# Bias folded into TensorE products, work moved between engines in norm and routing, and a finer last group

## What was changed

- The bias `bo` is written as three bf16 parts into partitions 0, 32 and 64 of `bo_rows` (zeros between), and for each group two matmuls of a column of ones with these 65 rows start the sums in `y_ps`; GpSimd's addition to the residual is gone.
- The normalisation of a group moves from VectorE to ScalarE (`Identity` with a scale of `rstd` and a bias of minus mean times `rstd`).
- The low half of expert 0 moves from GpSimd to VectorE, in three parts (`weight_low`): behind groups 5 and 7 and behind `place` of batch 2.
- The low half of expert 1 moves from VectorE behind the routing to GpSimd in the experts' stage, behind the second scatter.
- The counts of batch 2 stand ahead of the last logits, and `place` of batch 2 ahead of the last `shift`.
- The last group of the combine stage becomes three, of 2, 1 and 1 tiles.

```diff
@@ norm and routing, GpSimd
-            pool.wait_ge(const_in, 64)
-            for m in range(GROUPS):
-                loads = sum(len(place_rows(k % NCH)) for k in range(m + 1) if k % XB == m % XB)
-                pool.wait_ge(x_in[m % XB], 16 * loads)
-                nc.gpsimd.tensor_tensor(xres[:, m % XB], xres[:, m % XB],
-                                        bo[:, :].unsqueeze(1).to_broadcast([P, QT, C]), ALU.add).then_inc(biased, 1)
-                if 5 <= m:
-                    pool.wait_ge(split[0], m - 4)
-                    pool.sem_inc(passed, 1)
-                    last = nc.gpsimd.tensor_tensor(w["half"][:, 0, m - 5, 1, :], w["raw"][:, 0, m - 5, :],
-                                                   w["half"][:, 0, m - 5, 0, :], ALU.subtract)
-            last.then_inc(w["low"], 1)
@@ norm and routing, TensorE
                 if m < GROUPS:
+                    if m == 0:
+                        pe.wait_ge(bo_set, 3)
+                    else:
+                        pe.wait_ge(residual, m)
+
+                    for qt in range(0, QT, 2):
+                        nc.tensor.matmul(y_ps[:, qt:qt + 2, :], ones_b[0:BROWS, :],
+                                         bo_rows[0:BROWS, :].unsqueeze(1).to_broadcast([BROWS, 2, C]),
+                                         start=True, stop=False, skip_group_check=True)
                     pe.wait_ge(headsT_sb, m + 1)
-                    if m >= 1:
-                        pe.wait_ge(residual, m)
                     for qt in range(QT):
                         for ct in range(CT):
                             last = nc.tensor.matmul(y_ps[:, qt, :], headsT[:, m % 2, qt, ct, :], wo[:, ct, :],
-                                                    start=(ct == 0), stop=(ct == CT - 1))
+                                                    start=False, stop=(ct == CT - 1), skip_group_check=True)
...
+                    if r == GROUPS - 1:
+                        counts(BATCHES - 2)
                     pe.wait_ge(xT_sb, r + 1)
...
-            counts(BATCHES - 2)
             counts(BATCHES - 1)
@@ norm and routing, ScalarE
                     nc.scalar.activation(dev[:, (m - 1) % 2, :], agg[:, (m - 1) % 2, :, 1], ACT.Sqrt).then_inc(rooted, 1)
+                    act.wait_ge(scaled, m)
+                    for qt in range(QT):
+                        x = x1[:, (m - 1) * QT + qt, 0:C]
+                        last = nc.scalar.activation(x, x, ACT.Identity, bias=away[:, (m - 1) % 2, qt:qt + 1],
+                                                    scale=rstd[:, (m - 1) % 2, qt:qt + 1])
+                    last.then_inc(normed, 1)
@@ norm and routing, VectorE
                 link(V.reciprocal(rstd[:, par, :], dev[:, par, :]))
-                for qt in range(QT):
-                    t = m * QT + qt
-                    last = V.tensor_scalar(x1[:, t, 0:C], x1[:, t, 0:C], agg[:, par, qt, 0:1],
-                                           rstd[:, par, qt:qt + 1], ALU.subtract, ALU.mult)
-                last.then_inc(normed, 1)
+                V.scalar_tensor_tensor(out=away[:, par, :], in0=agg[:, par, :, 0], scalar=-1.0, in1=rstd[:, par, :],
+                                       op0=ALU.mult, op1=ALU.mult).then_inc(scaled, 1)
...
+            def weight_low(n):
+                dve.wait_ge(split[0], n + 1)
+                last = V.tensor_tensor(w["half"][:, 0, n, 1, :], w["raw"][:, 0, n, :], w["half"][:, 0, n, 0, :], ALU.subtract)
+                if n == 2:
+                    last.then_inc(w["low"], 1)
+
+            def bias_rows():
+                aside(V.memset(ones_b[:, :], 1.0))
+                link(V.memset(bo_rows[:, :], 0.0))
+                dve.wait_ge(bo_in, 16)
+                for k in range(3):
+                    at = slice(32 * k, 32 * k + 1)
+                    link(V.tensor_copy(bo_part[:, :], bo[:, :]))
+                    V.tensor_copy(bo_rows[at, :], bo_part[at, :]).then_inc(bo_set, 1)
+                    if k < 2:
+                        link(V.tensor_tensor(bo[:, :], bo[:, :], bo_part[:, :], ALU.subtract))
...
+                if m in (5, 7):
+                    weight_low((m - 5) // 2)
             choose(BATCHES - 2)
+            place(BATCHES - 2)
+            weight_low(2)
             shift(BATCHES - 1)
-            place(BATCHES - 2)
             choose(BATCHES - 1)
             place(BATCHES - 1)
...
-            weights_low(1)
             limits["DVE"] = load_bounds(dve, bounds)
@@ experts, GpSimd, behind the second scatter
+            pool.wait_ge(w_high, 2)
+            for n in range(3):
+                for at in PIECES:
+                    last = nc.gpsimd.tensor_tensor(wh[:, 1, n, 1, at], raw[:, 1, n, at], wh[:, 1, n, 0, at], ALU.subtract)
+            last.then_inc(w_low, 1)
@@ combine
+        GROUPS = [(m * QT, (m + 1) * QT) for m in range(B * NCH - 1)] + [(NT - 4, NT - 2), (NT - 2, NT - 1), (NT - 1, NT)]
-            for m in range(B * NCH):
-                tiles = range(m * QT, (m + 1) * QT)
-                some = slice(m * QT, (m + 1) * QT)
-                dve.wait_ge(higher_in[m], 16 * QT)
+            for m, (lo, hi) in enumerate(GROUPS):
+                tiles, some = range(lo, hi), slice(lo, hi)
+                dve.wait_ge(higher_in[m], 16 * (hi - lo))
```

More of the change, by code:

```diff
@@ L950, in stage_norm_route @@
         XB = 3
+        BROWS = 2 * 32 + 1
         BT = 2 * QT
@@ L956, in stage_norm_route @@
         bo = sb("bo", [P, C], F32)
+        bo_part = sb("bo_part", [P, C], BF16)
+        bo_rows = sb("bo_rows", [P, C], BF16)
+        ones_b = sb("ones_b", [P, P], BF16)
         ident = sb("identc", [P, P], F32)
@@ L963, in stage_norm_route @@
         rstd = sb("rstd", [P, 2, QT], F32)
+        away = sb("away", [P, 2, QT], F32)
         xnormT = sb("xnormT", [P, 2, QT, CT, P], F32)
@@ L1001, in stage_norm_route @@
         x_in = [sem(f"c_x_in{i}") for i in range(XB)]
-        biased = sem("c_biased")
+        bo_in = sem("c_bo_in")
+        bo_set = sem("c_bo_set")
         headsT_ps = sem("c_headsT_ps")
@@ L1009, in stage_norm_route @@
         rooted = sem("c_rooted")
+        scaled = sem("c_scaled")
         normed = sem("c_normed")
@@ L1024, in stage_norm_route @@
         split = [sem(f"c_split{i}") for i in range(2)]
-        passed = sem("c_passed")
         block = ctx.enter_context(nc.Block())
@@ L1038, in _ @@
             sp.dma_start(ident[:, :], d["c_ident"]).then_inc(const_in, 16)
+            sp.dma_start(bo[:, :], d["bo"].to_broadcast([P, C])).then_inc(bo_in, 16)
             sp.dma_start(wo[:, :, :], d["Wo"].rearrange("(t p) n -> p t n", p=P)).then_inc(const_in, 16)
-            sp.dma_start(bo[:, :], d["bo"].to_broadcast([P, C])).then_inc(const_in, 16)
             sp.dma_start(rw[:, :, :], d["rw"].rearrange("(t p) n -> p t n", p=P)).then_inc(const_in, 16)
@@ L1095, in counts @@
                 last.then_inc(counted, 1)
-            pe.wait_ge(const_in, 64)
+            pe.wait_ge(const_in, 48)
             for m in range(GROUPS + LAG):
@@ L1208, in statistics @@
                 dve.wait_ge(projected, m + 1)
-                dve.wait_ge(biased, m + 1)
+                loads = sum(len(place_rows(k % NCH)) for k in range(m + 1) if k % XB == m % XB)
+                dve.wait_ge(x_in[m % XB], 16 * loads)
                 V.tensor_tensor(x, y_ps[:, :, :], xres[:, m % XB], ALU.add).then_inc(residual, 1)
@@ L1277, in place @@
                 dve.wait_ge(ranked, j + 1)
[L1279 to L1286, removed]
+            def weight_low(n):
[13 more added lines that the diff above has]
+                        link(V.tensor_tensor(bo[:, :], bo[:, :], bo_part[:, :], ALU.subtract))
+            bias_rows()
             aside(V.memset(ones_h[:, :], 1.0))
@@ L1661, in stage_combine @@
         shift = sb("fshift", [P, NT], F32)
-        higher_in = [sem(f"f_higher_in{i}") for i in range(B * NCH)]
+        GROUPS = [(m * QT, (m + 1) * QT) for m in range(B * NCH - 1)] + [(NT - 4, NT - 2), (NT - 2, NT - 1), (NT - 1, NT)]
+        higher_in = [sem(f"f_higher_in{i}") for i in range(len(GROUPS))]
         summed = sem("f_summed")
@@ L1673, in _ @@
         def _(pool):
[L1675 to L1678, removed]
+            for m, (lo, hi) in enumerate(GROUPS):
+                for t in range(lo, hi):
+                    pool.indirect_dma_start(out=yb[:, t, :], out_offset=None, in_=g["ys"],
+                                            in_offset=bass.IndirectOffsetOnAxis(ap=slots[:, 1, t:t + 1], axis=0)
+                                            ).then_inc(higher_in[m], 16)
         @block.vector
         def _(dve):
-            for m in range(B * NCH):
-                tiles = range(m * QT, (m + 1) * QT)
-                some = slice(m * QT, (m + 1) * QT)
-                dve.wait_ge(higher_in[m], 16 * QT)
+            for m, (lo, hi) in enumerate(GROUPS):
+                tiles, some = range(lo, hi), slice(lo, hi)
+                dve.wait_ge(higher_in[m], 16 * (hi - lo))
```

(18 more changed lines are left out.)

## What the kernel has to compute

```python
# x: (2, 2048, 256); relative-position attention with 16 heads, then a mixture of 8 experts, top 2
x = _layernorm(x + attention(x) @ Wo + bo)           # norm 1
probs = softmax(x @ router_w.T)                       # routing, 4096 tokens, 8 experts
gates = top-2 of probs, the others zero
for e in range(8):
    y = gelu(x @ wg[e].T + bg[e]) * (x @ w1[e].T + b1[e])
    acc += (y @ w2[e].T + b2[e]) * gates[:, e]
x = _layernorm(x + acc)                               # norm 2
```

## Where the time went without the edit

| what | value |
|---|---|
| time, median of 3 runs | 2633.46 us (2626.4 to 2633.8) |
| the profiled execution, its own time | 2629.28 us |
| its span | 2627.5 us |
| granted clock of TensorE, mean | 0.95 |
| PE busy | 2395.5 us (91%) |
| DVE busy | 2054.3 us (78%) |
| ACT busy | 1485.5 us (57%) |
| POOL busy | 1001.9 us (38%) |

### One profiled run, no edit

The page is one execution under the profiler, slowest core; times in us unless marked ns, Lnnn a source line. Parts: engine busy times, 40 slices in busy tenths (PEclk is TensorE's granted clock), DMA queues, the critical chain, the costliest instruction groups (busy, mean ns, idle before and its releaser), DMA issues. The chain is left out here.

```text
span 2627.5 us, 59375 instructions
## 1 busy us (share of the span) xinstructions
PE 2395.5 (91%) x18088; PEld 1263.3 (48%) x18088; DVE 2054.3 (78%) x4521; ACT 1485.5 (57%) x2007; POOL 1001.9 (38%) x1205
## 2 busy tenths in 40 slices
PE   6769999999999999999999999999755999999990
PEld 3314333433343333333333343342554888888890
DVE  6678998998998998999899899994384566555554
ACT  4505666666666666666666676667432444444443
POOL 6703323432342234323422342243357333322274
PEclk9858999999999999999999999999877999999995
DMA  8763322132123122212222222210415222221154
GB/s 270 272 104 122 102 69 64 58 106 71 49 74 113 49 61 86 88 58 73 70 90 69 64 69 95 70 66 34 155 57 175 85 87 85 79 84 35 37 98 135
DMA packets 173474, 238.54 MB, mean 91 GB/s; under 512 B 37464, under 2 KB 138712, under 8 KB 171032
## 3 DMA queue, kind: packets, MB, share of 16 engines
q1 hardware_dynamic: 146760, 189.31, 23.0%
q10 hardware_dynamic: 17232, 28.84, 3.6%
q0 software_dynamic: 9216, 17.05, 2.6%
HBM read 114.77 MB, written 119.95 MB: 89 GB/s over the span
## 5 line engine op out<-in xcount | busy, mean ns | idle before, releaser
L828 DVE TENSOR_REDUCE part<-mx_ps 128x1 f32<-128x512 f32 (+1 forms) x2048 | 1240.3, 651 | 115.9 <-PE mx_ps L607 89.7
L772 ACT ACTIVATE prob<-sc_ps 128x1024 f32<-128x1024 f32 x1024 | 992.0, 1021 | 464.1 <-PE sc_ps L632 275.9
L607 PE MATMUL mx_ps<-kmax,qop 96*128 96x512 f16 (+3 forms) x2400 | 710.9, 349 | 30.2 <-DMA qop<-scratch_qk 26.2
L644 PE MATMUL acc<-prob,vals 128*32 128x512 f32 x4096 | 545.5, 605 | 6.0 <-POOL prob L894 6.0
L866 POOL TENSOR_SCALAR_AFFINE_SELECT prob<-prob 128x256 f32<-128x256 f32 x256 | 103.8, 406 | 1008.1 <-ACT prob L772 1008.1
L607 PEld LDWEIGHTS mx_ps<-kmax,qop 96*128 96x128 f16 x2400 | 210.0, 98 | 574.8 <-DVE part L828 331.2
L1495 PE MATMUL gu<-xh,half 128*128 128x256 f16 (+1 forms) x3744 | 392.1, 260 | 5.6 <-DVE xh L1603 5.6
L632 PE MATMUL sc_ps<-qop,kexp 97*128 97x512 f16 (+3 forms) x1280 | 360.3, 347 | 4.0 <-ACT joint L772 0.8
L1495 PEld LDWEIGHTS gu<-xh,half 128*128 128x128 f16 x3744 | 330.0, 98 | 43.3 <-issue 8.5
L629 PE MATMUL sc_ps<-qop,kexp 97*128 97x512 f16 (+3 forms) x1152 | 328.8, 349 | 1.7 <-ACT prob L772 1.1
L1621 DVE SCALAR_TENSOR_TENSOR hid<-gu,ball,act_out 128x256 f32<-128x256 f32 (+1 forms) x312 | 140.1, 449 | 221.7 <-ACT act_out L1548 218.6
(11 more groups left out here) (162 smaller groups left out, 2083.0 us busy)
## 6 DMA issues: line engine op xcount, KB each, us to landing
scratch_xs<-zero SPq DMA_DIRECT2D x32, 1056.0 KB, 4.6
scratch_ys<-zero SPq DMA_DIRECT2D x32, 1024.0 KB, 6.6
qop<-scratch_qk SPq DMA_DIRECT2D x480, 64.0 KB, 2.3
scratch_qk<-stg SPq DMA_DIRECT2D x16, 1028.0 KB, 4.3
raw<-in_w ACTq DMA_DIRECT2D x16, 1024.0 KB, 10.5
xin<-scratch_xs SPq DMA_DIRECT2D x41, 256.0 KB, 2.8
scratch_vs<-vst SPq DMA_DIRECT2D x16, 512.0 KB, 5.0
raw<-in_wg ACTq DMA_DIRECT2D x8, 1024.0 KB, 5.1
```

What stands on the lines that cost most here:

```text
L607: last = nc.tensor.matmul(bank[:, col:col + width], q(cls), kmax[0:NSPLIT, h, run[0] * P:run[0] * P + width], start=True, stop=True, skip_ ...
L644: last = nc.tensor.matmul(acc[32 * h:32 * h + 32, :], vals[:, key_block(c, step), h, :], prob[:, (2 * step + h // 2) % NP, h % 2, :], star ...
L772: nc.scalar.activation(into, sc_ps[:, pair, :, :], ACT.Exp, scale=SCALE).then_inc(exped, 1)
L828: nc.vector.reduce_max(into, mx_ps[:, pos % NM, 0:width], AX).then_inc(slot_free, 1)
```

## Expected

TensorE should set the pace but waits for VectorE. Terms 14 + 3 + 3 + 7 + 2 - 4 - 4 = 21 us, taken as 24 us, gave 2609 us, between 2599 and 2621.

## Timing with the edit

Run time stayed within half a per cent, down by 0.36%.

| what | before | after |
|---|---|---|
| median | 2633.78 us (20 executions, 2626.4 to 2636.9) | 2620.95 us (20 executions, 2612.85 to 2636.85) |
| ratio of the times | | 0.9964, 95% interval 0.9951 to 0.9977 |
| the profiled execution, its own time | 2629.28 us | 2616.81 us |
| its span | 2627.5 us | 2614.8 us |

The kernel became faster, by 0.36% in the ratio, 9.5 us of 2633.8; the medians differ by 12.8 us. The median hides the shape: of the 20 executions of the changed kernel 11 lie from 2612.9 to 2621.5 us and 9 from 2629.1 to 2636.9 us, with nothing between. The profiled one belongs to the shorter cluster.

A forecast was written before the change was run, and what follows sets the result against it.

The forecast's parts named there:

- the gap in the choice of experts: Norm and routing: TensorE idle 14.31 us while VectorE's small operations stretch beside GpSimd's splits; about 14 us expected back.
- the split that was to cost nothing: Experts' stage: GpSimd's added split, some 17 us, comes about 19 us before expert 1 begins, so costs nothing.
- The normalisation on ScalarE: Norm and routing: 2.07 us per group ahead of the logits' copy; with 2.3 us splits on VectorE, 4 us lost.
- The 3 us from the clock: Norm and routing: products right behind the gap ran near half clock; 3 us more expected back.
- The end of the stage: End of norm and routing: VectorE's splits, slowed scatters and GpSimd's idleness overlap; earlier slots and no split bring about 7 us.
- the earlier first sum: Start of norm and routing: the first sum waited for the biased residual; 3 us expected back.
- The bias products: Norm and routing: 16 bias products added, an estimated cost of 4 us.
- The combine stage: Last gather to last normalisation takes 6 us; a group of one tile shortens it, ScalarE still busy, so 2 us gained.
- The 3 us added at the end: Whole sum: 21 us raised to 24 us because the middle estimate of the gaps was called cautious.

## Looking back

### Why the prediction was wrong

The forecast was 24 us less, 2609 us. Measured were 9.5 us by the ratio and 12.8 us by the medians, 2620.95 us. The direction was right, and so was the largest term, the gap in the choice of experts; the size was not. The main cause is a stall that the change itself brought into part of the executions, and behind it, nearly as large, the price of normalising on ScalarE.

**The main cause: the split that was to cost nothing.** The change moved the low half of expert 1 to GpSimd, into the experts' stage, and the prediction said that it costs nothing because it ends some 19 us before expert 1 begins. It does end in time. But it is 24 operations on end, begun right behind the second scatter, at a moment when VectorE is about to copy the gates of a block. In part of the executions that copy, 128 partitions by two elements, then takes 14.7 us in place of 0.16 to 0.66, until the last split is done, and TensorE waits 11.7 us for VectorE. The executions fall in two clusters by it, the long ones some 15 us behind the short ones. All three long executions that were traced show it, two of them of the changed kernel as it is (2627.43 and 2630.57 us, the experts' stage at 591 us against 577). In the 20 executions of the result the nine long ones raise the mean by 6.8 us (2624.3 against 2617.5 for the short ones alone), of the 14.5 us by which 9.5 misses 24. Over all timings, of 47 executions of the changed kernel 17 lay above 2624 us (9 of 20, 4 of 12, 2 of 9, 2 of 6); 17 / 47 of 14.7 us is 5.3 us on average. With the splits back on VectorE behind the routing, alone or together with the normalisation, none of 12 executions was long. But the median of the first of these, 2617.58 us, is only 0.4 under that of the changed kernel in the same turns: what the stall costs is read from the traces and the two clusters, not from that median. The prediction asked only when the split is ready, and not whom it holds up while it runs.

The same thing had been read rightly one stage earlier, where VectorE's operation of 3.72 us stood beside a split of 4 us. The Trainium skill, page "SBUF — State Buffer", section "SBUF: two separate sides", has GpSimd and those VectorE instructions that run in a two-port mode or read two inputs from SBUF (these against a GpSimd instruction that reads SBUF) share a pair of ports under an exclusive lock, which the one that starts first holds for its whole instruction. The first stage agrees (an operation with two inputs, 3.72 us beside a split of 4.06). The experts' stage goes beyond it: the copy stood not for one instruction of 0.63 us but for a train of 24, and only sometimes.

What decides it is open. In the long executions the copy was issued 0.38 or 0.39 us behind the first split, in the short ones 0.18 us ahead. But with the splits made to wait for a step of ScalarE, copies issued 0.48 and 0.31 us behind them took 0.21 and 0.39 us, and none of 12 executions was long. Those splits came out of a wait, the others straight behind a scatter; whether that is the condition, or a narrow range of lags between 0.31 and 0.48 us, was not tried.

**The normalisation on ScalarE cost more than was set down.** The prediction gave it and the splits on VectorE 4 us together. With the normalisation alone put back on VectorE norm and routing took 112.3 us against 118.3, 6 us less, and the time fell to a median of 2612.04 us, 5.9 under the changed kernel in the same turns. The mechanism was named (ahead of the copy that the logits need, behind VectorE's choice); its size was missed. The waits for the copy, 8.8 us in five, are not the loss by themselves, for with the normalisation on VectorE 7.3 us of other waits stand there. The loss is the clock behind the waits: eight transposes took 1.91 us in place of 1.04, and TensorE was busy for 76.1 us in the stage where the same 436 matmuls took 71.3 with the normalisation put back.

**The 3 us from the clock** came only in part, for the same reason. The stretch at half clock behind the 14 us gap went, others came behind the new waits; the stage's mean granted clock is 0.73, and it was 0.72. Without the bias products TensorE was busy for 70.0 us in the stage against 71.3 before, and for 66.0 with the normalisation put back.

**The end of the stage.** Expected were 7 us from the split's leaving VectorE and from GpSimd's earlier scatters. The scatters were indeed through earlier: the last issue ended 109.6 us into the stage, against 127.1. But VectorE's 16 register loads, 10.3 us, had run beside the split and now end the stage alone. Behind VectorE's last table operation the stage became 1.6 us shorter, 0.7 because VectorE had no split and 0.9 because GpSimd, last before, no longer was; putting the split back lengthened the stage by 0.9. The step that failed took a row's duration for its share of the path, while the engine's sequencer worked behind it on something that the busy time doesn't count.

**The gap in the choice of experts**, 14 us, was right: from the stage's first transfer to the sum of the two choices of batch 0 it took 1926.76 - 1861.70 = 65.1 us before and 1915.49 - 1865.79 = 49.7 after. Of these 15.4 us, 1.7 came from the earlier first sum (15.16 to 13.43 us into the stage, 3 were expected), 13.7 from the gap.

**The bias products** take 0.60 us for a group at full clock and up to 1.06 at half clock, 6.1 us for the eight groups in the trace, against an estimate of 4. **The combine stage** gave 2.5 us from the start of the group before the last to the end (15.5 to 13.0), 2 were expected; 1.2 us of it went again ahead of that, where this group, which waits for its gathered rows, began 41.1 us into the stage in place of 39.8.

**The 3 us added at the end**, because the estimate was "cautious", had no row behind them. With the split of expert 1 and the normalisation both put back on VectorE, and the rest of the change kept, the kernel took a median of 2609.56 us in six executions. That this is the forecast number is luck in part: the 3 us without a row, and about 5 us too much for the stage's end, made up in it for the price of the two parts, which it had as nothing and as part of 4 us.

### What to carry to other kernels

Work moved to GpSimd "where it has time" must be checked against VectorE's small operations during that time, above all a train of many splits without a pause. In a timing with gaps look at the list of executions before the median: two clusters 15 us apart were one operation in one place, and only a trace of a long execution, not of a short one, shows it. And where waits move from one engine to another compare TensorE's busy time for the same matmuls as well: here the waits differed by 1.5 us and the busy time by 4.8. And before an operation's duration is taken off the path, ask what the same engine's sequencer does beside it: register loads and drains are in no busy time.

### What the runs showed of the hardware

- A VectorE copy of 128 x 2 f32 stood for 14.69 to 14.71 us beside 24 GpSimd subtractions on end (0.63 us each then, 0.70 when VectorE worked between them), in three of three long executions traced.
- One register load of a bound with its check took VectorE's sequencer 0.64 us (16 in 10.3 us), and these went on beside 6.70 us of its own computing (11.0 us with it, 10.3 without).
- One scatter's issue on GpSimd took 0.96 us by itself and 3.02 us beside a VectorE subtraction of 128 x 2048 f32 that lasts 2.29 us (at 1953.32). The Trainium skill, page "SBUF — State Buffer", section "SBUF: two separate sides", tells of such a lockout for copies of VectorE in a two-port mode; here it was a subtraction with two inputs beside which the issue took longer.
